# Rolling GpSimd's unrolled listing turns into a hardware loop, with the operands copied to fixed tiles

## The chip, the cores and the metric

The kernel runs on one core of a Trainium2 chip. The metric is the device time of one execution in microseconds, as the median of several runs. The engines are named TensorE (PE in the profile; PEld is its weight load), VectorE (DVE), ScalarE (ACT), GpSimd (POOL) and SyncE (SP).

## What is computed

One layer of a small language model, on 64 sequences of 128 tokens with 192 features. The token embedding is gathered from a quantized table, a Mamba-2 block with gate follows, and then two expert networks of four experts each. The part around the change is the last:

```python
h = hidden_states.reshape(-1, 192)                       # N = 8192 tokens
capacity = int(N / 4)
pc = softmax(h @ Wsc + bsc); route_c = argmax(pc)        # first router
dropped = _drop_mask(route_c, max(pc), capacity)         # what is over an expert's capacity
common = _expert_mix(h, route_c, W1c, b1c, W2c, b2c, 4)  # every token
pu = softmax(h @ Wsu + bsu); route_u = argmax(pu)        # second router
unique = _expert_mix(h, route_u, W1u, b1u, W2u, b2u, 4)
out = common + dropped[:, None] * unique                 # only for dropped tokens
```

An expert is `gelu(x @ W1 + b1) @ W2 + b2` with 768 hidden features.

## The kernel before

The kernel has two stages. Stage A (to about 600 us) computes embedding and the Mamba block in groups of four sequences and writes each token's normalized row and residual to `hr_dram`, and each token's number into `list_c`, sorted by the expert of the first router. The second stage works through **units** of 256 tokens of one expert. Two units (v = 0 and 1, which are also the two buffers) make a **turn**. There are 17 turns of the first router (m = 0), and then three of the second (m = 1), over the list `list_u` of dropped tokens.

In a unit, SyncE loads 256 token numbers (`ids`, and `ids_s` for the scatter). GpSimd's `gather_unit` (line 577) gathers the rows with two indirect DMAs (`xg`, line 586). TensorE transposes them (line 1184), multiplies by the first weights (lines 1197, 1201), ScalarE applies the activation (line 897), TensorE multiplies by the second weights (line 1213, banks cx and yb), and VectorE adds residual and bias (`res`, line 1756; `osb`, line 1766). GpSimd's `scatter_unit` (line 600) writes the rows out with two indirect DMAs (line 605), one unit behind; their queue entries carry a bounds check. The gather waits on the ids, on `f_r` and on `f_t`, which say that VectorE and TensorE are done with the older buffers.

Meanwhile VectorE and TensorE search the threshold of each expert's capacity, in turns 2 to 7. The result is `slot_u` (128 partitions x 64 columns), each token's slot in `list_u`, or a number out of bounds for tokens that aren't dropped. It is ready at 794 us. GpSimd then writes the token numbers `tok` to these slots, column by column: `list_dropped` (line 566) sends four indirect DMAs (line 570), each for one column of 128 tokens, and is called once per unit, behind gather and scatter. That is 64 DMAs over 16 units, in turns 8 to 15 (`LISTING` is 8, `LIST_T` is 8; `LIST_V` is 4 columns for either unit of a turn). The first block of four is called at line 651, the second at line 652, and the other fourteen in the Python loop at line 653, so that these seven turns stand unrolled in GpSimd's program, with constant wait values. The turns before (line 647) and after (line 655), and those of the second router (line 659), are hardware loops (`pool.Fori`).

In a hardware loop the waits' values are registers. `wait_apart` waits, and if the value is a register it lets the engine increment a semaphore of its own (`marks`) behind the wait:

```python
def wait_apart(eng, sem, value, marks):
    if not (isinstance(value, int) and value <= 0):
        eng.wait_ge(sem, value)
        if not isinstance(value, int):
            eng.sem_inc(marks, 1)
```

Work on one engine goes in program order. In stage A, `gather` (line 476) copies four indices to a fixed tile `gidx` on GpSimd, waits for the copy by a semaphore with a constant value, and sends four gathers from it (line 483).

Of the kernel before, what the change touches and what calls it, by code (L numbers as in the profile page):

```python
# [17 lines left out]
I32 = mybir.dt.int32  # L18
# [4 lines left out]
ds = bass.ds  # L23

P = 128
# [19 lines left out]
LINE = 16  # L45
# [12 lines left out]
LISTING = FIRST + SEARCH + 2  # L58
LIST_V = (4, 4)
LIST_T = SEQS // sum(LIST_V)  # L60
# [24 lines left out]
# [6 lines that stand above are left out]
# [54 lines left out]
def build(nc, A, out):  # L145
    with ExitStack() as ctx:
        def sb(name, shape, dt=F32, c=ctx):
            return c.enter_context(nc.sbuf_tensor(name, shape, dt))

        def sem(name):  # L150
            return ctx.enter_context(nc.semaphore(name))
# [7 lines left out]
        list_u = nc.dram_tensor("list_u", [NLIST, LINE], I32, kind="Internal").ap()  # L159
# [11 lines left out]
        tok = sb("tok", [P, SEQS, LINE], I32)  # L171
# [16 lines left out]
        slot_u = sb("slot_u", [P, SEQS], I32)  # L188
# [60 lines left out]
        zero = sb("zero", [P, SEQS])  # L249
        drop = sb("drop", [P, SEQS])  # L250
        slotf = sb("slotf", [P, SEQS])
        NC = NE * SEQS + NE
        cnt_a, cnt_b, ones_b, lt_b = (sb(n, [P, w], BF16) for n, w in (("cnt_a", NC), ("cnt_b", NC), ("ones_b", P), ("lt_b", P)))
        w1a_u = sb("w1a_u", [P, NE * F])
# [8 lines left out]
        def tile_bank(g, m):  # L263
# [28 lines left out]
        c_pool = sem("pool_chain")  # L292
        ch = {n: sem(f"chain_{n}") for n in STEPS}
        s_cmp, s_cnt, s_tab, s_slot = sem("compared"), sem("counted"), sem("tiles_listed"), sem("slots_found")
        s_su = [sem(f"listed_u{p}") for p in range(2)]
        s_dts, s_free = sem("dt_values"), sem("stage_a_done")
        s_early = sem("early_units_listed")
        marks_dve, marks_pe, marks_pool, marks_act, marks_sp = (
            sem(f"marks_{n}") for n in ("dve", "pe", "pool", "act", "sp"))
# [18 lines left out]
        def turn(m, i, turn_, body):  # L318
            for v in range(2):
                body(m, i, v, turn_)  # L320
# [130 lines left out]
        def _(pool):  # L451
# [113 lines left out]

            def list_dropped(i, p, n):

                c0 = i * sum(LIST_V) + p * LIST_V[0]
                for c in range(c0, c0 + n):
                    nc.gpsimd.indirect_dma_start(  # L570
                        out=list_u[:, :], out_offset=bass.IndirectOffsetOnAxis(ap=slot_u[:, c:c + 1], axis=0),
                        in_=tok[:, c, :], in_offset=None,
                        bounds_check=NE * LIST - 1, oob_is_err=False).then_inc(s_su[p], 16)

            before = [0]
# [43 lines left out]
            def listing(m, i, v, turn_):  # L619

                unit_body(m, i, v, turn_)
                list_dropped(i - LISTING, v, LIST_V[v])
# [26 lines left out]
            unit_body(0, LISTING, 0, LISTING)  # L649
            wait_apart(pool, s_slot, 1, marks_pool)  # L650
            list_dropped(0, 0, LIST_V[0])
            listing(0, LISTING, 1, LISTING)
            for i in range(LISTING + 1, LISTING + LIST_T):
                turn(0, i, i, listing)
            before[0] = turns(pool, 0, LISTING + LIST_T, 0, unit_body)
            pool.wait_ge(s_tab, 2)
# [11 lines left out]
            n = before[0] + n1  # L668
# [281 lines left out]
        def _(pe):  # L950
# [268 lines left out]
            def count(n):  # L1219

                pe.wait_ge(s_cmp, n + 1)
                mmul(misc[:, 0:NC], ones_b[:, :], cnt_a[:, :], start=True, stop=False)
                mmul(misc[:, 0:NC], lt_b[:, :], cnt_b[:, :], start=False, stop=True).then_inc(s_cnt, 1)

# [79 lines left out]
        def _(dve):  # L1304
# [294 lines left out]
            def step_on(ins):  # L1599
                nf[0] += 1  # L1600
                ins.then_inc(c_find, 1)
                dve.wait_ge(c_find, nf[0])
# [116 lines left out]
            def dropped():  # L1719
# [13 lines left out]
                step_on(last)  # L1733
                v.tensor_copy(cnt_a[:, NE * SEQS:NC], scn[:, :, SEQS - 1])
                v.tensor_copy(cnt(cnt_b), cmp_[:, :, :])
                tt(cnt(cnt_a), scn[:, :, :], cmp_[:, :, :], ALU.subtract).then_inc(s_cmp, 1)

            def slots():
# [5 lines left out]
                v.tensor_copy(slot_u[:, :], slotf[:, :]).then_inc(s_slot, 1)  # L1744
                turn_table(1, misc[0:1, NE * SEQS:NC])

# [184 lines left out]
```

## Time and profile before

| | |
|---|---|
| median of 3 runs | 1074.31 us (1070.86 to 1074.54) |
| the profiled execution | 1070.86 us, of which the span of the core's instructions is 1069.1 us |
| TensorE busy | 925.8 us (87%), mean granted clock 0.959 of full |
| VectorE, ScalarE, GpSimd busy | 692.9 us (65%), 583.3 us (55%), 518.9 us (49%) |
| DMA | 61.54 MB, mean 58 GB/s |

Times in the rows are microseconds from the start of the span unless marked ns. "Idle before" is the time that the engine did nothing ahead of the instruction, and behind the arrow stands what ended it; "issue" means that it waited for nothing that the profile shows. Waits, register moves and branches are handled by an engine's sequencer and don't count as busy. Time that an engine idles costs nothing unless the engine is on the path that sets the end.

### The profile page before, as it was taken

How to read it: one execution, taken by the hardware profiler on the slowest of the kernel's cores; microseconds unless marked ns; L12 is line 12 of the kernel's file. 1: busy time of each engine (PE TensorE's matmuls, PEld its weight loads, DVE VectorE, ACT ScalarE, POOL GpSimd, SP SyncE). 2: the span in 40 equal slices, each digit the busy share in tenths (PEclk: the TensorE clock that was granted, in tenths of full speed). 3: DMA queues.
4: the chain of work that ended last, by engine and by line, in shares of the span. 5: the costliest groups of instructions: out<-in, count | busy, mean ns of one | idle time of the engine just before them, and what ended most of it. 6: DMA issues, size and time to landing. Idle time of an engine off the chain costs nothing.

```text
span 1069.1 us, 19874 instructions
## 1 busy us (share of the span) xinstructions
PE 925.8 (87%) x5743; PEld 602.2 (56%) x5744; DVE 692.9 (65%) x2047; ACT 583.3 (55%) x1195; POOL 518.9 (49%) x590
## 2 busy tenths in 40 slices
PE   0778898888988998889889788899988999999985
PEld 0233455455544654555445556677766676777774
DVE  3788999999999999999979515576671221212120
ACT  2767886787768767877775343233232323233330
POOL 6232545356354362561522526433427777775552
PEclk9899999999999999999998789999998999999997
DMA  4920011011101110110000122123431212222220
GB/s 101 320 62 5 16 46 43 5 47 46 46 3 45 45 44 5 46 47 31 3 31 30 49 62 79 49 73 110 147 92 48 69 50 66 56 63 77 66 61 18
DMA packets 50001, 61.54 MB, mean 58 GB/s; under 512 B 22524, under 2 KB 41688, under 8 KB 49412
## 3 DMA queue, kind: packets, MB, share of 16 engines
q0 software_dynamic: 16704, 30.54, 10.0%
q1 hardware_dynamic: 28580, 24.93, 7.7%
q10 hardware_dynamic: 4640, 5.13, 1.6%
q8 instruction: 38, 0.62, 0.3%
q14 instruction: 39, 0.32, 0.1%
HBM read 36.24 MB, written 25.92 MB: 58 GB/s over the span
## 4 chain that ended last, share of the span: by engine, by line
PE 43%; DVE 25%; ACT 14%; issue 9%; POOL 6%; DMA 1%; DVEq 0%; ACTq 0%; POOLq 0%
DVE xbc L1429 9%; PE cx L1213 7%; PE yb L1213 7%; PE mm L1201 6%; PE mm L1197 5%; PE sg L1197 4%; POOL list_c L534 4%; PE mm L1051 4%; PE mm L1055 3%; ACT ht L897 2%; DVE mix L1449 2%; ACT h L688 2%; DVE st L1319 2%; DVE ybuf L1462 2%; ACT xbc L716 1%
## 5 line engine op out<-in xcount | busy, mean ns | idle before, releaser
L1429 DVE SCALAR_TENSOR_TENSOR xbc<-mm,cw,xbc 128x508 f32<-128x508 f32 (+2 forms) x231 | 168.5, 741 | 24.1 <-ACT xbc L716 18.2
L1051 PE MATMUL mm<-xt_a,win_a 128*128 128x512 f32 x248 | 145.1, 669 | 37.7 <-DVE xbc L1429 28.8
L897 ACT ACTIVATE ht<-mm,b1s 128x256 f32<-128x256 f32 x102 | 44.7, 472 | 222.2 <-PE sg L1201 219.7
L509 POOL TENSOR_TENSOR ybuf<-ybuf,zs 128x384 f32<-128x384 f32 x64 | 69.5, 1085 | 105.4 <-DVE ybuf L1462 105.3
L586 POOL DMA_INDIRECT xg<-hr_dram,ids x80 | 80.6, 1008 | 80.7 <-DVE res L1756 44.3
L605 POOL DMA_INDIRECT out_dram<-osb,ids_s x80 | 81.9, 1023 | 64.4 <-DVE osb L1766 38.4
L716 ACT ACTIVATE xbc<-mm,cb,cw 128x512 f32<-128x512 f32 x77 | 56.6, 775 | 95.4 <-PE mm L1055 95.4
L1766 DVE TENSOR_TENSOR osb<-cx,res 128x192 f32<-128x192 f32 x40 | 14.2, 356 | 127.3 <-PE cx L1213 125.7
L1197 PE MATMUL mm<-fx_a,w1a_t 128*128 128x256 f32 x240 | 81.9, 424 | 13.7 <-issue 7.6
L1201 PE MATMUL mm<-fx_b,w1b_t 64*128 64x256 f32 x240 | 85.3, 436 | 0.0
L1201 PE MATMUL sg<-fx_b,w1b_t 64*128 64x256 f32 x240 | 85.3, 436 | 0.0
L534 POOL DMA_INDIRECT list_c<-tok,desti x64 | 67.0, 1046 | 34.9 <-DVE desti L1542 17.7
L1213 PE MATMUL cx<-w2s,ht 128*128 x408 | 78.3, 339 | 6.3 <-ACT ht L897 4.8
L1051 PEld LDWEIGHTS mm<-xt_a,win_a 128*128 128x128 f32 x248 | 39.4, 200 | 66.3 <-DVE xbc L1429 39.8
L1449 DVE SCALAR_TENSOR_TENSOR mix<-dec,cbm 128x768 f32<-128x768 f32 x64 | 71.8, 1121 | 6.5 <-ACT dec L701 6.4
L1213 PEld LDWEIGHTS cx<-w2s,ht 128*128 128x128 f32 x408 | 67.9, 196 | 10.8 <-issue 10.6
L1197 PE MATMUL sg<-fx_a,w1a_t 128*128 128x256 f32 x240 | 73.7, 390 | 0.0
L483 POOL DMA_INDIRECT gath<-in_table_dram,gidx x64 | 63.6, 994 | 19.6 <-issue 14.6
L1213 PE MATMUL yb<-w2s,ht 128*128 x408 | 72.5, 328 | 0.0
L570 POOL DMA_INDIRECT list_u<-tok,slot_u x64 | 62.5, 977 | 19.5 <-issue 19.2
L969 PE MATMUL sg<-rows_s,rows_t 32*128 32x384 f32 x256 | 62.8, 568 | 9.5 <-ACT rows_s L741 8.4
L1055 PE MATMUL mm<-xt_b,win_b 64*128 64x512 f32 x248 | 70.9, 649 | 0.0
(271 smaller groups left out, 2056.8 us busy)
## 6 DMA issues: line engine op xcount, KB each, us to landing
hr_dram<-hr SPq DMA_DIRECT2D x16, 768.0 KB
w2s<-in_w2c_dram SPq DMA_DIRECT2D x4, 576.0 KB, 7.8
w2s_u<-in_w2u_dram ACTq DMA_DIRECT2D x4, 576.0 KB
list_c<-fill SPq DMA_DIRECT2D x2, 1032.0 KB, 12.6
list_u<-fill SPq DMA_DIRECT2D x2, 1032.0 KB, 18.9
w1a<-in_w1c_dram SPq DMA_DIRECT2D x4, 384.0 KB, 6.6
w1a_u<-in_w1u_dram ACTq DMA_DIRECT2D x4, 384.0 KB
xg<-hr_dram,ids POOLq DMA_INDIRECT x80, 3.1
```

The lines of the kernel that those rows point to most:

```text
L509: nc.gpsimd.tensor_tensor(ybuf[:, p, :, js], ybuf[:, p, :, js], zs[:, p, :, js], ALU.mult).then_inc(s_y2, 1)
L534: nc.gpsimd.indirect_dma_start(out=list_c[:, :], out_offset=bass.IndirectOffsetOnAxis(ap=desti[:, p, j:j + 1], axis=0), in_=tok[:, GS * fi ...
L586: nc.gpsimd.indirect_dma_start(out=xg[:, v, t, :], out_offset=None, in_=rows, in_offset=bass.IndirectOffsetOnAxis(ap=ids[:, v, t, 0:1], ax ...
L605: nc.gpsimd.indirect_dma_start(out=out_rows, out_offset=bass.IndirectOffsetOnAxis(ap=ids_s[:, v, t, 0:1], axis=0), in_=osb[:, v, t, :], in ...
L716: nc.scalar.activation(xbc[:, p, m, :], tile_bank(g2, m)[:, :], ACT.Identity, bias=cb[:, m:m + 1], scale=cw[:, m, TAPS - 1:TAPS]).then_inc ...
L1051: mmul(tile_bank(g2, m)[:, :], win_a[:, column(m):column(m) + P], xt_a[:, p, :], start=True, stop=False)
L1055: mmul(tile_bank(g2, m - 1 + n)[:, :], win_b[r, c0:c0 + P], xt_b[r, p, :], start=False, stop=True).then_inc(s_mm, 1)
L1197: mmul(o[n], w1a_t[:, v, (3 * n + c) * P:(3 * n + c + 1) * P], fx_a[:, :], start=True, stop=False)
L1201: last = mmul(o[n], w1b_t[r, v, c * P:(c + 1) * P], fx_b[r, :], start=False, stop=True)
L1213: last = mmul(outp[t][:, 0:D], ht[:, v, k, t * P:(t + 1) * P], w2_[:, ds(e * (FC * D) + k * D, D)], start=(k == 0), stop=(k == FC - 1))
L1429: ins = stt(out=dst_[:, :, back:L], in0=src[:, :, 0:L - back], scalar=cw[:, m, TAPS - 1 - back:TAPS - back], in1=dst_[:, :, back:L], op0=A ...
L1449: stt(out=mix[:, j % 2, :, :], in0=dec[:, j % 2, :, :], scalar=1.0, in1=cbm[:, :].unsqueeze(1).broadcast_to([P, HEADS, P]), op0=ALU.min, o ...
```

## The change

`list_dropped` no longer points its DMAs at `slot_u` and `tok` directly. It first copies the block's four columns of both, on GpSimd, into two fixed tiles (one half for either unit of a turn), waits until the block before of the same half has landed, and, behind the copies, until they are done; the four DMAs then read the fixed tiles, so that their addresses don't depend on the turn. The turns 9 to 15 become a hardware loop. The number and size of all DMAs stay.

```diff
+        slot4, tok4 = sb("slot4", [P, 2, max(LIST_V)], I32), sb("tok4", [P, 2, max(LIST_V), LINE], I32)
...
+        s_s4 = sem("slot_copied")
...
             def list_dropped(i, p, n):
 
-                c0 = i * sum(LIST_V) + p * LIST_V[0]
-                for c in range(c0, c0 + n):
+                g, c0 = 2 * i + p, i * sum(LIST_V) + p * LIST_V[0]
+                wait_apart(pool, s_su[p], 16 * LIST_V[p] * i, marks_pool)
+                nc.gpsimd.tensor_copy(slot4[:, p, 0:n], slot_u[:, ds(c0, n)])
+                nc.gpsimd.tensor_copy(tok4[:, p, 0:n, :], tok[:, ds(c0, n), :]).then_inc(s_s4, 1)
+                wait_apart(pool, s_s4, g + 1, marks_pool)
+                for j in range(n):
                     nc.gpsimd.indirect_dma_start(
-                        out=list_u[:, :], out_offset=bass.IndirectOffsetOnAxis(ap=slot_u[:, c:c + 1], axis=0),
-                        in_=tok[:, c, :], in_offset=None,
+                        out=list_u[:, :], out_offset=bass.IndirectOffsetOnAxis(ap=slot4[:, p, j:j + 1], axis=0),
+                        in_=tok4[:, p, j, :], in_offset=None,
                         bounds_check=NE * LIST - 1, oob_is_err=False).then_inc(s_su[p], 16)
...
             list_dropped(0, 0, LIST_V[0])
             listing(0, LISTING, 1, LISTING)
-            for i in range(LISTING + 1, LISTING + LIST_T):
+            with pool.Fori(LISTING + 1, LISTING + LIST_T) as i:
                 turn(0, i, i, listing)
```

## Rows read from the trace of the kernel before

**Rows 1.** The page, busy time, share of the span and instructions of each engine.
```profile
PE 925.8 (87%) x5743; PEld 602.2 (56%) x5744; DVE 692.9 (65%) x2047; ACT 583.3 (55%) x1195; POOL 518.9 (49%) x590
```

**Rows 2.** Windows 840 to 972 and 972 to 1002: length, busy (x count), TensorE clock, DMA.
```profile
840.00:972.00 132.00, 123.34 (x663) 91.84 (x662) 27.29 (x64) 42.99 (x117) 100.38 (x102) 1.00 0.23 63
972.00:1002.00 30.00, 30.00 (x169) 23.46 (x167) 6.94 (x17) 9.86 (x27) 13.30 (x13) 1.00 0.25 70
```

**Rows 3.** GpSimd timeline, two units: start, duration, instruction [idle before, what ended it].
```profile
865.27 0.98 POOL L570 DMA_INDIRECT list_u<-tok,slot_u  x1 [0.30 <-issue]
...
870.41 1.04 POOL L586 DMA_INDIRECT xg<-hr_dram,ids  x1 [0.30 <-DVE osb L1766]
...
875.65 0.98 POOL L570 DMA_INDIRECT list_u<-tok,slot_u  x1 [0.30 <-issue]
```

**Rows 4.** GpSimd by line, 840 to 972: count | busy us, mean ns | idle before.
```profile
L570 POOL DMA_INDIRECT list_u<-tok,slot_u x48 | 46.9, 977 | 14.6 <-issue 14.6
```

**Rows 5.** Chain that ended last, pieces in order of time: start, us, what.
```profile
870.41 0.72 POOL xg L586
...
871.75 3.35 DMA xg<-hr_dram,ids
...
978.84 1.95 PE cx L1213 x12
...
988.21 1.95 PE cx L1213 x12
```

**Rows 6.** GpSimd timeline, first and last block of list writes and the gathers behind.
```profile
802.93 0.98 POOL L570 DMA_INDIRECT list_u<-tok,slot_u  x1 [0.30 <-issue]
...
808.05 1.00 POOL L586 DMA_INDIRECT xg<-hr_dram,ids  x1 [0.30 <-issue]
...
962.36 0.98 POOL L570 DMA_INDIRECT list_u<-tok,slot_u  x1 [0.30 <-issue]
963.64 1.04 POOL L586 DMA_INDIRECT xg<-hr_dram,ids  x1 [0.30 <-DVE osb L1766]
```

**Rows 7.** TensorE timeline, 812 to 818 us.
```profile
812.49 0.47 PE L1184 MATMUL tp<-ident,xg 128*128 128x128 f32 x1 [3.85 <-DMA xg<-hr_dram,ids]
...
813.58 4.20 PE L1213 MATMUL cx<-w2s,ht 128*128 x12
```

**Rows 8.** GpSimd timeline, first gather of a turn of the rolled loop of line 659.
```profile
1017.12 1.00 POOL L586 DMA_INDIRECT xg<-hr_dram,ids  x1 [0.31 <-issue]
```

**Rows 9.** GpSimd timeline at the start: small operations and the gathers of gidx.
```profile
7.77 0.95 POOL L483 DMA_INDIRECT gath<-in_table_dram,gidx  x1 [0.30 <-issue]
8.72 0.19 POOL L480 COPY gidx<-xids 128x4 int32<-128x4 int32 x1
9.18 0.96 POOL L483 DMA_INDIRECT gath<-in_table_dram,gidx  x1 [0.27 <-POOL gidx L480]
...
22.24 0.23 POOL L496 TENSOR_SCALAR more<-rstd 128x4 f32<-128x4 f32 x1
22.43 0.20 POOL L497 TENSOR_TENSOR shift<-minus,rstd 128x4 f32<-128x4 f32 x1
...
23.04 1.12 POOL L483 DMA_INDIRECT gath<-in_table_dram,gidx  x1 [0.29 <-POOL gidx L480]
```

**Rows 10.** GpSimd by line and form: an operation of 128x128.
```profile
L465 POOL TENSOR_SCALAR_AFFINE_SELECT ident<-ones 128x128 f32<-128x128 f32 x1 | 0.3, 287 | 0.0
```

**Rows 11.** Timeline around 972 us: VectorE result, and GpSimd scatter that waits for it.
```profile
971.46 0.36 DVE L1766 TENSOR_TENSOR osb<-cx,res 128x192 f32<-128x192 f32 x1 [5.89 <-PE cx L1213]
...
972.74 1.01 POOL L605 DMA_INDIRECT out_dram<-osb,ids_s  x1 [1.57 <-DVE osb L1766]
```

**Rows 12.** VectorE timeline between one unit's work and the next product.
```profile
861.40 0.56 DVE L1756 TENSOR_TENSOR res<-xg,b2s 128x384 f32<-128x384 f32 x1 [0.17 <-issue]
867.85 0.36 DVE L1766 TENSOR_TENSOR osb<-cx,res 128x192 f32<-128x192 f32 x1 [5.89 <-PE cx L1213]
```

**Rows 13.** DMA issues by line: a small load of list entries, KB, us to landing.
```profile
ids<-list_c SPq DMA_DIRECT2D x34, 16.0 KB, 1.7
```

## The prediction

> **What bounds the kernel now.** I read the page first, then the windows, then GpSimd's timeline, then the chain of waits. The page puts TensorE on top (925.8 of 1069.1 us busy) and GpSimd far below (518.9) [rows 1]. These are averages over stages, and the change touches one stage only: the sixteen units in which GpSimd also writes the list of dropped tokens, 802.9 to 963.3 us [rows 6]. A table of windows separates that stage from the one behind it [rows 2]: from 840 to 972 TensorE is busy 123.34 of 132 us, at full granted clock, and from 972 to 1002, once the listing is over, 30.00 of 30. So something holds TensorE back by some 7% exactly while the listing runs.
>
> GpSimd's own timeline says what [rows 3]. A unit is four list writes, two gathers of xg and two scatters, eight indirect DMAs; each starts 0.30 us after the one before has ended, whatever the semaphores ask, and the next unit's block starts 10.38 us after this one's (865.27 to 875.65). By line [rows 4] a list write is busy 977 ns and 0.30 idle, so four of them are 5.1 us of the 10.38. That 0.30 us stands in front of practically every DMA, so no wait shows: GpSimd is saturated, although "busy" shows 76%. The chain confirms it [rows 5]: it goes through the xg gather of GpSimd at 870.41 and its landing (3.35 us) into TensorE; later, with no list writes, TensorE repeats every 9.37 us (978.84 to 988.21) and is its own bound. Listing therefore costs about 1.0 us a unit beyond TensorE's need, and what is added to GpSimd there is added to the end, one for one. The first block counts too: it stands at 802.93, the gather behind it goes at 808.05, and TensorE, at its transpose at 812.49, had been idle 3.85 us for it [rows 6, 7]. The last block stands ahead of the gather at 963.64 [rows 6]. No block is spared: 16 blocks count. The slack that opens in between (TensorE runs slow and late after 812) is used up before the last gather, because GpSimd's queue never pauses in those 160 us.
>
> **The change, part by part.** *The loop rolled up* (turns 9 to 15, fourteen of the sixteen blocks). The same DMAs go out; added are registers for the waits' values, a semaphore increment behind each register wait, and a branch per turn. In the stage of the second router, which is such a loop already, the first gather of a turn, behind the branch, an If and its waits, starts 0.31 us after the scatter before it (1017.12) [rows 8]: bookkeeping fits under the 1 us that a DMA takes. Cost 0; without that cover it would be a few instructions of tens of ns. Gain 0 too: the unrolled blocks show the same 0.30 us. Code size buys nothing that the trace shows.
>
> A rule of the Trainium skill speaks against this part ("Runtime: NRT & Kernel Launch", Instruction fetch mechanics): a taken branch whose target is no longer in the sequencer's small window stalls for a fetch. The row of the loop behind shows none (0.31 us); what such a stall would make is rival 3.
>
> *The wait on s_su* of the same parity's earlier block: those writes were issued two units (some 21 us) earlier and are long landed. Cost 0. Even if it held something up, behind it stand the gather and scatter of the next unit.
>
> *Two copies per block* (the slots, 128x4 int32; the token numbers, 128x64 int32). The first has its like in the trace: gidx, 128x4 int32, 0.19 us, starting in the moment at which the DMA before it ends (7.77 + 0.95 = 8.72) [rows 9]. Two small GpSimd operations in a row start 0.19 us apart (22.24, 22.43) [rows 9]. The second copy has none: below it lies a 128x4 operation (0.20 at the least, and 0.18 if it costs no more than the first), above it one on 128x128 (0.29) [rows 9, 10]; I take 0.23, between them. Together 0.42 us.
>
> *The wait for the copies, then the DMA.* This is the largest term and the trace offers two prices. Where a constant wait stands directly in front of the DMA, as between gidx and its gather, the DMA starts 0.27 or 0.29 us after the copy has ended [rows 9], no more than the usual 0.30. But the new wait is on a register's value, followed by an increment of the marks semaphore, and these list DMAs have a register move for their bounds check between wait and DMA. The scatter of line 605 in the loop at 972 has just that shape: osb ends at 971.46 + 0.36 = 971.82, the scatter starts at 972.74, so 0.92 us [rows 11]. My reading: a wait that stands apart stops the sequencer, and the DMA's preparation, otherwise done under the DMA before, is laid bare. The new wait has that form in fourteen blocks, and in the two static ones the move stands in between as well. I take 0.92, in place of the 0.30 between DMAs: 0.62 us. Both ends stay in the range. That first DMA took 1.01 us in place of the 0.98 of a list write: 0.03 [rows 4, 11]. (It took 1.12 in the gidx form, and 0.96, for up to 0.17 over the 0.95 of the others [rows 9].)
>
> *Neighbours.* Could VectorE disturb the copies? They would run 5.2 us behind the unit's gather, where before the list writes begin (870.41 to 875.65); in that place VectorE is idle, from 861.96 to 867.85 in the unit before [rows 3, 12]. Cost 0. The Trainium skill ("GPSIMD Engine Reference", Specifications) says that GpSimd shares its SBUF interfaces with VectorE and contends with some VectorE modes; with VectorE idle there it adds nothing to the sum, and met in full it would belong to rival 3.
>
> *TensorE.* It will stand idle some 2 us per unit in place of 1. After its 3.85 us gap the clock was lowered, and a twelve-matmul product took 4.20 us (from 813.58) [rows 7] where the later ones fit in 9.37 us a unit. Should it fall once or twice in the stage, TensorE makes it up inside its 2 us of slack per unit, as it did after 813, so 0.
>
> **Sum.** A block: 0.19 + 0.23 + 0.62 + 0.03 = 1.07 us; sixteen: 17.1 us. The profiled execution took 1070.86 us (its span 1069.1 and 1.8 around it): 1088.0. It was the fastest of three; the median is 3.4 us higher, at 1074.31, so for the median I forecast 1091.4 us. Bounds of the block: below, 0.16 for the first copy (9.18 less 8.72, less 0.30 [rows 9]) and 0.18 for the second, 0.34 us, 5.4 us in all; above, 0.21 + 0.29 + 0.62 + 0.15 (a first DMA of 1.12 in place of 0.97) = 1.27 us, 20.3 in all.
>
> **Rivals.**
> 1. *The waits come cheap* (the sequencer prepares the DMA ahead, as with gidx): a block costs 0.42 - 0.01 + 0.17 = 0.58, 9.3 us, so 1083.6. For it: both gidx groups shown. Against it: the form of the wait.
> 2. *Hidden, so not slower* (the other side). If the 0.30 us between DMAs is time in which GpSimd's cores are free for both copies, and the wait's release is also under it, a block costs at most 0.42 - 0.30 = 0.12, 1.9 us: 1076.2, no measurable change. It decides from a block below 0.34 us on. For it: a copy does start right at the end of a DMA. Against it: the 0.27 to 0.29 us appears again behind the copy. A real gain would need the pace of GpSimd to be something that the loop removes, and I find no gap to remove.
> 3. *Dearer than the rows.* A refetch at each of the six taken branches: no row prices it; the nearest round trip is an ids load, 1.7 us to landing [rows 13], six times 10 us on top: 1101.6. Or VectorE collides with copies. For it: this body is longer than the loop that showed 0.31. Against it: that 0.31.
>
> **Chances and range.** The forecast (14 to 21 us more) 0.62; rival 1 (5.4 to 14 us) 0.16; rival 3 (over 21 us) 0.10; rival 2 0.08; and 0.04 for faster by a cause that I don't see. A measurement of this kernel tells about 0.5%, 5.4 us, from no change. So slower 0.88, same 0.08, faster 0.04. The range takes in rival 1 with the faster base (1070.9 + 9.3 = 1080.2) and the upper bound over the median (1074.3 + 20.3 = 1094.6), with some room for rival 3: 1080 to 1098.
>
> **What the profile after would show.** GpSimd's blocks repeat about every 11.4 us from 840 on, in place of 10.38. Before each first list write stands about 0.92 us of idle behind the second copy (0.29 would be rival 1). The copies take 0.18 and 0.23 us. TensorE's busy share in the stage falls from 0.93 to about 0.82. From the last list write to the end it is as long as now, 106 us (963.34 to 1069.1). First gathers of a turn stand 0.3 us behind the scatter; 2 us and more would be rival 3. The prediction is wrong if GpSimd pauses elsewhere in a unit, if the copies stretch past 0.3 us, or if the period stays at 10.4.

## The result, and the profile after

The changed kernel takes 1091.07 us (median of 4 runs, 1089.62 to 1095.14), the kernel before 1074.42 (4 runs): 1.0165 times as long, 95% interval 1.0139 to 1.0192. By the medians that is 16.7 us more; 17.1 us were forecast.

The windows show the stage first. Each row gives a window, its length, then busy time and count of TensorE, its weight loads, VectorE, ScalarE and GpSimd, then TensorE's granted clock as a share of full speed, the busy share of the DMA engines and GB/s. The rows are most of one unit, a stretch in which the clock was lowered, the listing stage from 840 on, and the stage behind:

```profile
877.00:888.00 11.00, 9.31 (x52) 6.83 (x50) 2.20 (x5) 2.83 (x8) 8.24 (x10) 1.00 0.21 56
888.60:892.00 3.40, 3.40 (x12) 3.40 (x11) 0.04 (x1) 0.18 (x1) 2.79 (x3) 0.50 0.08 11
...
840.00:987.00 147.00, 130.04 (x658) 100.06 (x656) 27.49 (x62) 42.55 (x114) 106.68 (x129) 0.94 0.20 54
990.00:1020.00 30.00, 29.78 (x166) 22.42 (x165) 6.59 (x16) 11.15 (x32) 15.10 (x15) 1.00 0.26 74
```

Against [rows 2], TensorE's share in the listing stage fell from 0.93 to 0.88, and behind it TensorE is full as before: the cost stays inside the stage.

GpSimd's timeline of one block of the changed kernel answers to [rows 3]:

```profile
874.94 0.99 POOL L611 DMA_INDIRECT out_dram<-osb,ids_s  x1 [0.30 <-issue]
875.93 0.21 POOL L572 COPY slot<-slot_u 128x4 int32 x1
876.06 0.25 POOL L573 COPY tok<-tok 128x64 int32 x1
877.19 0.99 POOL L576 DMA_INDIRECT list_u<-tok,slot  x1 [0.88 <-POOL tok L573]
878.48 0.97 POOL L576 DMA_INDIRECT list_u<-tok,slot  x1 [0.30 <-issue]
...
888.45 0.99 POOL L576 DMA_INDIRECT list_u<-tok,slot  x1 [0.89 <-POOL tok L573]
```

The first copy starts where the scatter ends, the second 0.13 us later, both are done at 876.31, and the DMA starts 0.88 us after that. The block behind stands 11.26 us on (877.19 to 888.45), where it was 10.38. The chain of the same kernel takes that 0.88 us apart, with the pieces of GpSimd's sequencer (POOLq):

```profile
876.13 0.18 POOL tok L573
876.32 0.02 issue
876.34 0.02 POOLq L90
876.36 0.06 issue
876.42 0.03 POOLq L576
876.45 0.51 issue
876.96 0.03 POOLq L576
876.99 0.20 issue
877.19 0.34 POOL list_u L576
877.53 0.51 issue
878.04 0.03 POOLq L576
```

The wait ends with the copy, the increment of the marks semaphore (line 90, 876.34) and the register move for the bounds check (876.42) follow, then 0.51 us of "issue", the next DMA's move (876.96), and the DMA starts. I read the 0.51 us as the sequencer's preparation of this DMA: behind the first write's start the chain has 0.51 us again ahead of the next move (877.53 to 878.04), and there it lies under the running DMA.

The first and the last block, which answer to [rows 6], and the one irregular place of the stage:

```profile
806.90 1.00 POOL L611 DMA_INDIRECT out_dram<-osb,ids_s  x1 [0.30 <-issue]
807.89 0.21 POOL L572 COPY slot<-slot_u 128x4 int32<-128x4 int32 x1
...
809.08 0.99 POOL L576 DMA_INDIRECT list_u<-tok,slot  x1 [0.81 <-POOL tok L573]
...
893.58 1.00 POOL L592 DMA_INDIRECT xg<-hr_dram,ids  x1 [0.30 <-issue]
...
899.97 0.99 POOL L576 DMA_INDIRECT list_u<-tok,slot  x1 [0.88 <-POOL tok L573]
903.00 0.97 POOL L576 DMA_INDIRECT list_u<-tok,slot  x1 [2.04 <-issue]
...
986.14 0.99 POOL L592 DMA_INDIRECT xg<-hr_dram,ids  x1 [0.30 <-issue]
```

From the scatter at 806.90 to the gather behind the last block at 986.14 are 179.24 us. Before, the same stretch began 1.30 us ahead of the first list write, at 801.63, and ended at 963.64 [rows 6]: 162.01. The difference, 17.2 us, is the change's cost in the trace. The rest of the 22.8 us between the two profiled executions (1093.7 and 1070.86) is 5.3 us that this one came later into the stage and 0.3 us behind it; such spreads don't come from the change: the control kernel further below, which has neither copies nor loop, reached the same scatter at 806.52. The gather at 893.58 is the first of a turn, just behind the loop's branch: 0.30 us, no stall.

By blocks (start of the second copy, its length, the longer gap, and 0.01 for a first write of 0.99 us in place of 0.98): fourteen with a register wait at 0.13 + 0.25 + (0.88 - 0.30) + 0.01 = 0.97 us, two with a constant one (0.81 and 0.80) at 0.89, 15.4 us in all, and once 2.04 - 0.30 = 1.74 us at 903.00. That makes 17.1.

The blocks themselves are not all alike. An undisturbed one is only 0.88 us longer than before (11.26 against 10.38), because its eight DMAs are together 0.1 us shorter (7.85 us from 877.19 on, 7.95 from 865.27 on before). Five others, from 820.28, 854.35, 888.45, 912.95 and 946.93, last 11.48 to 11.58 us. In each of them TensorE's clock falls, and one gather or scatter of GpSimd takes 1.19 to 1.30 us in place of about 1.0:

```profile
860.77 1.30 POOL L592 DMA_INDIRECT xg<-hr_dram,ids  x1 [0.30 <-issue]
```

Each of these five DMAs starts up to 0.22 us behind the start of a VectorE instruction. Whether that is what stretches it isn't shown by a run. These five cost some 1.4 us over 11.26 a block, about what the shorter DMAs save.

### The profile page after: what moved, and what is told of

Same layout as the page of the kernel before. It is cut to its first block, busy times and chain, and to the rows that moved or that the text cites. A ratio compares the mean times of both kernels' runs of the same rounds, so it can differ in the third digit from the quotient of the medians.

```text
span 1091.9 us, 20110 instructions
## 1 busy us (share of the span) xinstructions
PE 941.4 (86%) x5743; PEld 613.0 (56%) x5744; DVE 692.4 (63%) x2047; ACT 583.9 (53%) x1195; POOL 526.2 (48%) x622
## 4 chain that ended last, share of the span: by engine, by line
PE 40%; DVE 25%; issue 13%; ACT 12%; POOL 7%; DMA 2%; POOLq 1%; DVEq 0%; ACTq 0%
DVE xbc L1435 11%; PE cx L1219 6%; PE mm L1057 5%; PE yb L1219 4%; PE mm L1061 4%; PE mm L1207 4%; PE mm L1203 4%; PE sg L1203 3%; POOL out_dram L611 2%; PE sg L975 2%; DVE mix L1455 2%; ACT rows_s L747 2%; ACT h L694 2%; ACT xbc L722 2%; POOL list_u L576 1%
## 5 line engine op out<-in xcount | busy, mean ns | idle before, releaser
L1057 PE MATMUL mm<-xt_a,win_a 128*128 128x512 f32 x248 | 148.1, 681 | 35.7 <-DVE xbc L1435 26.7
L1219 PE MATMUL cx<-w2s,ht 128*128 x408 | 86.8, 365 | 5.5 <-issue 5.2
L536 POOL DMA_INDIRECT list_c<-tok,desti x64 | 64.7, 1011 | 34.9 <-DVE desti L1548 17.7
L1219 PEld LDWEIGHTS cx<-w2s,ht 128*128 128x128 f32 x408 | 75.6, 214 | 10.1 <-issue 9.9
L576 POOL DMA_INDIRECT list_u<-tok,slot x64 | 62.5, 977 | 30.3 <-issue 15.1
L1061 PE MATMUL mm<-xt_b,win_b 64*128 64x512 f32 x248 | 75.1, 685 | 0.0
```

The source lines that it names most:

```text
L576: nc.gpsimd.indirect_dma_start(out=list_u[:, :], out_offset=bass.IndirectOffsetOnAxis(ap=slot4[:, p, j:j + 1], axis=0), in_=tok4[:, p, j, ...
L1057: mmul(tile_bank(g2, m)[:, :], win_a[:, column(m):column(m) + P], xt_a[:, p, :], start=True, stop=False)
L1061: mmul(tile_bank(g2, m - 1 + n)[:, :], win_b[r, c0:c0 + P], xt_b[r, p, :], start=False, stop=True).then_inc(s_mm, 1)
L1219: last = mmul(outp[t][:, 0:D], ht[:, v, k, t * P:(t + 1) * P], w2_[:, ds(e * (FC * D) + k * D, D)], start=(k == 0), stop=(k == FC - 1))
```

## The experiments

**Copies and waits without the loop.**

```diff
-            with pool.Fori(LISTING + 1, LISTING + LIST_T) as i:
+            for i in range(LISTING + 1, LISTING + LIST_T):
                 turn(0, i, i, listing)
```

> The copies and the waits of the changed kernel, with turns 9 to 15 unrolled again and constant wait values. If copies and the bare preparation of the DMA behind the wait cost the time: each block 0.38 us for the copies and 0.80 in place of 0.30 us for the wait (the form of the static blocks in the changed kernel's trace), 0.9 us a block, 14 us in all, 1088 to 1090 us; GpSimd's blocks repeat every 11.2 us, and the single gap of 2.04 us that the changed kernel's trace has at 903.0 is gone if it belongs to the loop. If rolling is what costs: within 5 us of the kernel before.

Measured: 1089.65 us, ratio 1.0134 (1.0098 to 1.0169), so 14.4 us over the kernel before by the ratio (15.1 by the medians; that kernel's median in these rounds is 1074.55). GpSimd's timeline of a block:

```profile
873.70 0.25 POOL L573 COPY tok<-tok 128x64 int32<-128x64 int32 x1
874.75 0.99 POOL L576 DMA_INDIRECT list_u<-tok,slot  x1 [0.80 <-POOL tok L573]
876.04 0.97 POOL L576 DMA_INDIRECT list_u<-tok,slot  x1 [0.30 <-issue]
```

Nearly all of the cost is there without the loop. The register wait with its marks adds 0.08 us (0.88 against 0.80), 1 us over fourteen blocks; that is read from the traces, as the two times lie within each other's spread. The 2.04 us gap is there too, at 900.41, in the ninth block again, so it isn't the loop's.

**The copies early.** The block's copies are issued ahead of the unit's gather and scatter, the wait stays at the list writes.

```diff
+                copy_block(i - LISTING, v, LIST_V[v])
                 unit_body(m, i, v, turn_)
-                list_dropped(i - LISTING, v, LIST_V[v])
+                send_block(i - LISTING, v, LIST_V[v])
```

> Rolled as in the changed kernel, but a unit's two copies are issued ahead of its gather and scatter, so that four DMAs lie between them and the wait. Exposed preparation: the 0.58 us of the wait vanishes in fifteen blocks, the 0.38 us of the copies stays: 15 x 0.38 + 0.97 = 6.7 us, 1081 us; first list writes 0.30 us behind the scatter. If the copies themselves, or contention with VectorE, are the larger part: 1086 us or more, with copies longer than 0.25 us.

Measured: 1081.43 us, ratio 1.0056 (1.0035 to 1.0078), 6.0 us by the ratio. GpSimd's timeline:

```profile
870.18 0.22 POOL L572 COPY slot<-slot_u 128x4 int32 x1
870.31 0.26 POOL L573 COPY tok<-tok 128x64 int32 x1
870.73 1.01 POOL L595 DMA_INDIRECT xg<-hr_dram,ids  x1 [0.16 <-issue]
...
876.18 0.97 POOL L579 DMA_INDIRECT list_u<-tok,slot  x1 [0.31 <-issue]
```

The gap before the list write is 0.31 us: the wait, still there, costs nothing once it has been met in advance. The DMA behind the copies, which waits for none of them, starts after 0.16 us, not 0.30, so a block costs 0.39 - 0.14 = 0.25 us here, less than the 0.38 expected. Fifteen such blocks and the first one at 0.89 make 4.6 us, and the stretch from the first scatter to the last gather is 166.54 us in this trace, 4.5 more than before. That the time came out at the expected 1081 us is in part the spread of the runs. Part of the 0.30 between two DMAs is time that a small operation can use, which is the true half of rival 2.

**VectorE makes the copies.** VectorE copies one block ahead, behind its `rest`, with a wait on `s_su`; GpSimd's `list_dropped` keeps only its wait on the copies and the four DMAs, in the rolled loop.

```diff
+            def copying(m, i, v_, turn_):
+                common(m, i, v_, turn_)
+                if v_ == 0:
+                    copy_block(i - LISTING, 1)
+                elif not (isinstance(i, int) and i == LISTING + LIST_T - 1):
+                    copy_block(i - LISTING + 1, 0)
...
-            before[0] = turns(dve, 0, FIRST + SEARCH + 2, 0, common)
+            copy_block(0, 0)
+            with dve.Fori(LISTING, LISTING + LIST_T - 1) as i:
+                turn(0, i, i, copying)
+            turn(0, LISTING + LIST_T - 1, LISTING + LIST_T - 1, copying)
+            before[0] = turns(dve, 0, LISTING + LIST_T, 0, common)
```

> Rolled as in the changed kernel, but VectorE makes the copies, a unit ahead, and GpSimd only waits for them. If registers, marks, branches and satisfied waits are free under the DMAs and GpSimd's added time is all of the cost: as the kernel before, 1072 to 1077 us, with blocks every 10.4 us. If rolling costs by itself (refetches at the branch, register work): 1080 us or more, with gaps over 0.3 us in GpSimd's row.

Measured: 1074.56 us, ratio 0.9998 (0.9976 to 1.0021). Its GpSimd row reads like the kernel before:

```profile
874.51 1.00 POOL L607 DMA_INDIRECT out_dram<-osb,ids_s  x1 [0.30 <-issue]
875.82 0.98 POOL L572 DMA_INDIRECT list_u<-tok,slot  x1 [0.30 <-issue]
877.10 0.98 POOL L572 DMA_INDIRECT list_u<-tok,slot  x1 [0.30 <-issue]
```

Rolling the loop, with registers, marks and the wait, costs nothing that the times show (the interval reaches some 2.5 us to either side), and neither do the copies on VectorE. In this trace the stretch from scatter to gather is 163.66 us, 1.65 more than before: five gathers take 1.20 to 1.36 us, each starting just behind VectorE's `res`, with the copies following during the gather. This is the version to keep if the loop is wanted; it is not faster than the kernel before.

**One more wait, between the copies.**

```diff
-                nc.gpsimd.tensor_copy(slot4[:, p, 0:n], slot_u[:, ds(c0, n)])
+                nc.gpsimd.tensor_copy(slot4[:, p, 0:n], slot_u[:, ds(c0, n)]).then_inc(s_s5, 1)
+                wait_apart(pool, s_s5, g + 1, marks_pool)
```

> The changed kernel with one more register wait, between the two copies. If the wait itself is cheap and only a DMA behind it is dear (its preparation laid bare), the second copy starts 0.1 to 0.3 us behind the first's end in place of 0.08 before it: 0.2 to 0.4 us a block more, 3 to 6 us over the changed kernel, 1094 to 1097 us. If every register wait on GpSimd's own work costs 0.6 us: 0.7 us a block more, 11 us, 1102 us.

Measured: 1095.36 us, 1.0187 (1.0154 to 1.0219), 4.3 us over the changed kernel by the medians. The intervals of the two kernels overlap; in the traces the stretch from scatter to gather is 183.19 us against 179.24, 3.95 more. A block in GpSimd's timeline:

```profile
869.38 0.21 POOL L573 COPY slot<-slot_u 128x4 int32 x1
869.83 0.24 POOL L575 COPY tok<-tok 128x64 int32 x1 [0.24 <-POOL slot L573]
870.95 0.99 POOL L578 DMA_INDIRECT list_u<-tok,slot  x1 [0.88 <-POOL tok L575]
```

The same form of wait costs 0.24 us ahead of a copy and 0.88 ahead of a DMA: the wait is the small part, what the sequencer does for the DMA behind it the large one.

**What stands between wait and DMA.** Two prices were open, 0.27 to 0.29 and 0.92. The next two kernels write without bounds check, so that the register move is gone. Tokens that aren't dropped get a row each behind the list, in place of a slot out of bounds. The first is otherwise the unrolled kernel with copies, the second the changed kernel.

```diff
-        list_u = nc.dram_tensor("list_u", [NLIST, LINE], I32, kind="Internal").ap()
+        list_u = nc.dram_tensor("list_u", [NLIST + NT, LINE], I32, kind="Internal").ap()
...
-                step_on(ts(drop[:, :], drop[:, :], -NO_SLOT, NO_SLOT, ALU.mult, ALU.add))
+                step_on(v.tensor_copy(away[:, :], tok[:, :, 0]))
+                step_on(ts(away[:, :], away[:, :], float(NLIST), None, ALU.add))
+                step_on(ts(drop[:, :], drop[:, :], -1.0, 1.0, ALU.mult, ALU.add))
+                step_on(tt(drop[:, :], drop[:, :], away[:, :], ALU.mult))
...
-                        in_=tok4[:, p, j, :], in_offset=None,
-                        bounds_check=NE * LIST - 1, oob_is_err=False).then_inc(s_su[p], 16)
+                        in_=tok4[:, p, j, :], in_offset=None).then_inc(s_su[p], 16)
```

> The unrolled kernel with copies, and list writes without bounds check: tokens that aren't dropped get slots of their own behind the list, one row each, so all rows are written. The register move between wait and DMA is gone, and a constant wait stands directly before the DMA, as with gidx. If what stands between wait and DMA decides the price: the first list write starts 0.27 to 0.29 us behind the copy, in place of 0.80, and lasts about 1.1. If any wait on a fresh result costs 0.8: the gap stays at 0.8.

Measured: 1082.15 us, 1.0066 (1.0044 to 1.0088), 7.1 us. A block:

```profile
857.44 0.26 POOL L574 COPY tok<-tok 128x64 int32<-128x64 int32 x1
857.98 0.98 POOL L577 DMA_INDIRECT list_u<-tok,slot  x1 [0.28 <-POOL tok L574]
```

> The changed kernel with the same list writes without bounds check. The register move is gone, the wait on a register's value and the marks increment stay. If anything that keeps the wait apart from the DMA lays its preparation bare: the gap is still 0.8 us or more. If the move was the cause: 0.3 us.

Measured: 1090.84 us (two runs), 1.0149 (1.0119 to 1.0178). A block in the loop:

```profile
875.18 0.26 POOL L574 COPY tok<-tok 128x64 int32 x1
876.26 0.98 POOL L577 DMA_INDIRECT list_u<-tok,slot  x1 [0.82 <-POOL tok L574]
```

So both prices are real and the form decides: 0.28 us for a constant wait directly ahead of the DMA, 0.82 with the register wait and its marks increment between, 0.80 with the register move alone between (first experiment), 0.88 with both. The second of these two kernels shows two of the prices in one trace: its two static blocks, with a constant wait, have 0.28 us, its fourteen rolled ones 0.82 or 0.83. Which of register wait and increment makes the 0.82 wasn't separated. The long first DMA (1.12 us) of the gidx form [rows 9] did not come back; it took 0.98, so that part of the expectation missed.

> Control for the two before: the kernel before, without copies, with the same list writes without bounds check. If the rows written behind the list cost nothing, list writes take 0.95 to 0.98 us and stand 0.30 us apart, and the time is that of the kernel before, within 3 us.

```diff
-                        in_=tok[:, c, :], in_offset=None,
-                        bounds_check=NE * LIST - 1, oob_is_err=False).then_inc(s_su[p], 16)
+                        in_=tok[:, c, :], in_offset=None).then_inc(s_su[p], 16)
```

Measured: 1074.48 us, 0.9997 (0.9980 to 1.0015), with its list writes as before:

```profile
873.29 0.96 POOL L571 DMA_INDIRECT list_u<-tok,slot_u  x1 [0.31 <-issue]
```

The extra rows cost nothing, and neither does the register move where it lies under a DMA, so the two kernels above can be read against the kernel before.

**The gap of 2.04 us.** By count it stood ahead of GpSimd's 256th DMA, in the changed kernel and in those with unrolled copies and with two waits.

```diff
             for g in range(2):
                 gather(g)
+            for j in range(GS):
+                nc.gpsimd.indirect_dma_start(
+                    out=extra[:, j, :], out_offset=None, in_=A["table"][:, :],
+                    in_offset=bass.IndirectOffsetOnAxis(ap=gidx[:, 1, j:j + 1], axis=0)).then_inc(s_more, 16)
+            pool.wait_ge(s_more, 16 * GS)
```

> The changed kernel with four more indirect gathers on GpSimd at its start, into a tile that nobody reads. In three of the profiles the single gap of 2.04 us stands before the same DMA by count, GpSimd's 256th. If it goes by the count of DMAs, the 256th is now four DMAs earlier in the unit, the second gather of xg, where the sequencer has run ahead again: the gap is gone or shorter, and nothing stands before the second write of the ninth block. If it belongs to the time or to this block, it stays at the ninth block's second write, 2.04 us.

Measured: 1097.02 us (two runs), 1.0207 (1.0177 to 1.0236), with the gap where it was, at the ninth block's second write:

```profile
904.30 0.99 POOL L578 DMA_INDIRECT list_u<-tok,slot  x1 [0.88 <-POOL tok L575]
907.32 0.97 POOL L578 DMA_INDIRECT list_u<-tok,slot  x1 [2.04 <-issue]
```

The count of GpSimd's DMAs is not it: the gap now stands ahead of the 260th. What it is stays open; it may belong to this write of the list or to something that goes with it. The traces bear out this much: it shows only where the first write of a block starts late behind the copies, which fits a pause of the sequencer that is otherwise hidden, as it works ahead of the running DMA. It is 2.04 or 1.98 us in the five kernels with 0.80 us or more in front of the first write, 0.47 at the same write in the one with 0.28, and no longer than the usual 0.30 in the kernel before, in the one with early copies, in VectorE's and in the control.

## Why the prediction was right, point by point

- *The bound.* That GpSimd paces the listing stage although it is 76% busy, and that sixteen blocks count in full, held: 17.2 us more from scatter to gather, 105.8 us from there to the end against 105.5, and the copies on VectorE gave back all that the times can show. The chain was a weak witness for it: before the change, between 800 and 972 us, it passes through GpSimd only from 804 to 809 and at 870 us, and otherwise through TensorE and ScalarE. What shows the pace is that the end moved with GpSimd's added time in each kernel, down to 0.25 us a block with the early copies.
- *Rolling costs nothing.* Held (0.9998), and so did the point against the fetch stall: 0.30 us behind the branch at 893.58. By the rule of the Trainium skill named in the prediction ("Runtime: NRT & Kernel Launch", Instruction fetch mechanics) a stall needs a target that has left the window; no trace here shows such a stall.
- *The copies*, put at 0.42 us: they took 0.38, since the second starts 0.13 us behind the first, not 0.19. It lasts 0.25 (0.23 was taken), always within 0.251 and 0.264: VectorE never disturbed it.
- *The wait and the DMA*, put at 0.62 us: 0.58 in the loop, 0.50 in the two static blocks. The choice of the row with the same form (0.92) over the gidx row was what made the forecast right; the sizes that followed are 0.88 and, for the gidx form, 0.28. The reading behind it, a DMA's preparation laid bare, is borne out by the two-waits and the early-copies kernels.
- *What cancelled.* The block was 0.10 to 0.18 us dearer in the forecast than on the chip, 1.7 us in all, and the one gap of 2.04 us, 1.74 more than usual, was not foreseen. Together they make 17.1 us, which is closer than the working deserved: without the pause it would have been 15.4. The prediction named a pause elsewhere in a unit as a sign of being wrong; there is one, in one unit of sixteen.
- *TensorE.* Its share was to fall to 0.82 and fell to 0.88, and the step that failed is the clock: I allowed for one or two falls in the stage, and there were six, of about 3.4 us each, at half the full clock (the window from 888.6 shows 0.50, that is 1.2 GHz). Slower matmuls count as busy; in the undisturbed stretch from 877 to 888 the share is 9.31 of 11.00, 0.85. Over the whole unit (877.19 to 888.45) it is 9.45 of 11.26, 0.84, where the forecast took 9.37 of 11.4. Ahead of the fall at 888.6 TensorE had been idle 1.42 us for the gather. That TensorE makes a fall up in its slack held: 3.4 us at half the clock lose 1.7, less than the 1.9 us of slack in a unit (11.26 - 9.37). That the falls cost 0 is not quite so: the five blocks with a fall before the last one are 0.2 to 0.3 us longer than their neighbours, 1.4 us in all, hidden in the sum because the stage's other DMAs were together about as much shorter.

## What to carry to other kernels

An engine whose row shows the same short gap before every DMA is saturated, whatever its busy share says; there a microsecond more of it per unit is a microsecond per unit of the kernel. Before putting a copy and a wait in front of an indirect DMA on GpSimd, look for an idle engine that can do the copy a unit ahead, or issue the copy a few DMAs early; the wait itself is then free. When the trace offers two prices for one step, take the row whose instructions between wait and work are the same.

## What was not expected of the hardware

A wait's price on GpSimd depends on what stands between it and the DMA: 0.28 us with nothing, 0.80 with one register move, 0.82 with a register wait and a semaphore increment, 0.88 with both, against 0.24 us ahead of a copy. The 0.30 us between two DMAs shrinks to 0.16 behind a copy that the DMA doesn't wait for. A gather or scatter of GpSimd takes 1.19 to 1.36 us instead of about 1.0 in some blocks of the listing stage, in the changed kernel and in VectorE's each time shortly behind the start of a VectorE instruction; the cause isn't shown. And there is the pause of 2.04 us (1.98 in one kernel), once per execution profiled, at the same write of the list in five kernels, whose cause is open.
